# Expert blocks: four quarter-row gathers and 32x32 transposes on VectorE in place of one gather and TensorE transposes

## The chip, the cores and the metric

The kernel runs on one core of a Trainium2 chip. The metric is the device time of one execution in microseconds (us). Of the engines, PE is TensorE, DVE is VectorE, ACT is ScalarE, POOL is GpSimd and SP is SyncE, which here only issues DMAs.

## The reference

One layer: `x = x + conv_attention(ln(x))`, then `t = t + moe(ln(t))` over 4096 tokens of 512 channels. The change touches only the routed experts of the second half. Cut to what matters:

```python
topk_p, topk_i = jax.lax.top_k(router_probs, 6)          # 64 experts, 6 a token
expert_in = zeros((E, C + 1, D)).at[se, safe_slot].set(x_flat[st])   # rows sorted by expert
hg = jnp.einsum('ecd,efd->ecf', expert_in, w_gate)       # d = 512, f = 256
hu = jnp.einsum('ecd,efd->ecf', expert_in, w_up)
expert_out = jnp.einsum('ecf,edf->ecd', silu(hg) * hu, w_down)
```

All data is fp32.

## The kernel before

The program has five stages one after the other, each closed by a block end: layer norm and angle tables, qkv with convolution and rotary (to about 900 us), attention with routing (to about 1510 us), the expert blocks (`expert_blocks`, 1516 to 2802 us), and the shared expert with the combination of rows (`shared_and_combine`, to the end). Only the fourth stage is changed.

**Work of the expert stage.** The token numbers of each expert lie in `ids_d` in DRAM, cut into blocks of 128 tokens (P = 128). There are up to 256 blocks (NB), 216 of which are used with these inputs, and they are worked four to a turn (R = TURN = 4), so slot `s` of a turn has buffers of its own (`ids[s]`, `xg[s]`) and other tiles are double (`xT`, `ps_x`, `ps_u`). For block b:

1. POOL, `load_ids` (L1091): a DMA brings 128 token numbers from `ids_d` to `ids[s]`, one to a partition. It is issued two blocks ahead, and waits until the gather that last used this `ids[s]` has landed.
2. POOL, `fetch` (L1098): one indirect DMA gathers 128 rows of 2 KB from `tn_d` to `xg[s]`, token on partition. It waits until PE has turned block b-4, which frees `xg[s]`.
3. PE, `turn_x` (L1130): four transposes of 128x128 against the identity, into PSUM `ps_x`, so that channels lie on partitions.
4. DVE, `copy_x` (L1237): one copy of 128x512 from `ps_x` to `xT` in SBUF.
5. PE, `up` (L1146): four matmuls of 512 columns (gate and up weights beside each other), `ps_u <- xT, w`. Each fp32 matmul shows as two records.
6. ACT, `silu` (L1203), then DVE, `gated` (L1241): `h = silu(gate) * up`.
7. PE, `turn_h` (L1156), ACT, `copy_h` (L1198), PE, `down` (L1164) and ACT, `copy_y` (L1210) with the store of 128 rows to `rows_d`.

**The order is written out by hand**, and each engine works its list in order. In one step s, PE does turn_h(s-1), up(s), turn_x(s+1), down(s-1). DVE does gated(s), copy_x(s+1). ACT does copy_h(s-1), silu(s), copy_y(s-1). POOL does load_ids(s+2), fetch(s), and runs ahead of the others as far as its waits let it. SP loads the weights of each expert into one of four slots. `pipeline` (L988) runs a first turn, a loop over the middle turns, and a last turn on every engine.

Of the kernel before, what the change touches and what calls it, by code (L numbers as in the profile page):

```python
# [12 lines left out]
C = 512  # L13
# [51 lines left out]
def wait(eng, sem, value):  # L65

    if isinstance(value, int) and value <= 0:
        return
    eng.wait_ge(sem, value)
# [915 lines left out]
        self.later_turns = sb("later_turns", [1, 1], i32)  # L985


def pipeline(eng, width, count, first, step, last, link=None, links=0, last_turn=None):  # L988

    first()
    for s in range(1, width):
        step(0, s)
    with eng.Fori(1, count - 1) as j:
        if link is not None:
            link.enter(j, links)
        if last_turn is None:
            for s in range(width):
                step(j, s)  # L1000
        else:
            with eng.If(j < last_turn):
                for s in range(width):
                    step(j, s)
        if link is not None:
            link.leave(j, count - 2)
    if last_turn is None:
        last_turn = count - 1
    for s in range(width - 1):
        step(last_turn, s)  # L1010
    last(last_turn)


def expert_blocks(nc, experts, tn_d, ids_d, rows_d, k_sb, blocks, shared):
# [3 lines left out]

    UP, DOWN = CC * 2 * F, FC * C
    with ExitStack() as ctx:
        sb = lambda n, s, d=fp32: ctx.enter_context(nc.sbuf_tensor(n, s, d))
        sem = lambda n: ctx.enter_context(nc.semaphore("d_" + n))
        ps = lambda n: ctx.enter_context(nc.psum_tensor(n, [P, CH], fp32))
        w = sb("w", [P, W_SLOTS, UP + DOWN])
        zero = sb("zero", [P, C])
        ids = [sb(f"ids{s}", [P, 1], i32) for s in range(4)]
        xg = [sb(f"xg{s}", [P, C]) for s in range(4)]
        xT = [sb(f"xT{s}", [P, C]) for s in range(2)]  # L1030
        sg = [sb(f"sg{s}", [P, F]) for s in range(2)]
        h = [sb(f"h{s}", [P, F]) for s in range(2)]
        hT = [sb(f"hT{s}", [P, F]) for s in range(2)]
        y = [sb(f"y{s}", [P, C]) for s in range(4)]
        ps_x, ps_u, ps_h, ps_y = [[ps(f"{n}{s}") for s in range(2)] for n in ("ps_x", "ps_u", "ps_h", "ps_y")]
        ids_in, x_in, y_out = [[sem(f"{n}{s}") for s in range(4)] for n in ("ids_in", "x_in", "y_out")]
        w_in, zero_set, cleared = sem("w_in"), sem("zero_set"), sem("cleared")
        shared_in = [sem(f"shared_in{n}") for n in range(len(shared))]
        x_turned, x_copied, up_done, silu_done, h_done, h_turned, h_copied, down_done, y_copied = [
            sem(n) for n in ("x_turned", "x_copied", "up_done", "silu_done", "h_done", "h_turned", "h_copied", "down_done", "y_copied")]  # L1040
        passed, passed_pool, passed_act = sem("passed"), sem("passed_pool"), sem("passed_act")

        R = TURN
# [3 lines left out]
        with nc.Block() as block:  # L1047
# [35 lines left out]
            @block.gpsimd  # L1083
            def _(pool):
                def load_ids(j, i):

                    s = i % R
                    row = pool.value_load(blocks.row[0:1, bass.ds(R * j + i, 1)], min_val=0, max_val=SLOTS - P)
                    wait(pool, x_in[s], 16 * (j + i // R))
                    settled(pool, passed_pool)  # L1090
                    pool.dma_start(ids[s][:, :], ids_d[bass.ds(row, P), :]).then_inc(ids_in[s], 16)  # L1091

                def fetch(j, s):

                    pool.wait_ge(ids_in[s], 16 * j + 16)
                    wait(pool, x_turned, R * j + s - R + 1)
                    settled(pool, passed_pool)
                    nc.gpsimd.indirect_dma_start(out=xg[s][:, :], out_offset=None, in_=tn_d,  # L1098
                                                 in_offset=bass.IndirectOffsetOnAxis(ids[s][:, :], 0)).then_inc(x_in[s], 16)

                def step(j, s):
                    load_ids(j, s + 2)
                    fetch(j, s)

                last_turn = last_used(pool)
                load_ids(0, 0)
                load_ids(0, 1)
                for s in range(R):
                    step(0, s)
                with pool.Fori(1, TURNS - 1) as j:  # L1110
                    with pool.If(j < last_turn):
                        for s in range(R):
                            step(j, s)
                for s in range(R):
                    if s < R - 2:
                        load_ids(last_turn, s + 2)
                    fetch(last_turn, s)

            @block.tensor
            def _(pe):  # L1120
                ident = k_sb[:, K_ID:K_ID + P]

                def turn_x(j, i):
                    s = i % R
                    b = R * j + i
                    pe.wait_ge(x_in[s], 16 * (j + i // R + 1))
                    wait(pe, x_copied, b - 1)
                    for c in range(CC):
                        at = slice(c * P, (c + 1) * P)
                        last = nc.tensor.transpose(ps_x[i % 2][:, at], xg[s][:, at], ident)  # L1130
                    last.then_inc(x_turned, 1)

                def weights(b):

                    return pe.value_load(blocks.slot[0:1, bass.ds(b, 1)], min_val=0, max_val=W_SLOTS - 1)
# [3 lines left out]

                def up(j, s, expert, slot):  # L1140
                    b = R * j + s
                    pe.wait_ge(x_copied, b + 1)
                    pe.wait_ge(w_in, 16 * expert + 16)
                    wait(pe, h_done, b - 1)
                    for c in range(CC):
                        last = nc.tensor.matmul(ps_u[s % 2][:, :], xT[s % 2][:, c * P:(c + 1) * P], w[:, bass.ds(slot, 1), c * 2 * F:(c + 1) * 2 * F].rearrange("p a n -> p (a n)"),  # L1146
                                                start=c == 0, stop=c == CC - 1)
                    last.then_inc(up_done, 1)
# [17 lines left out]
                    last.then_inc(down_done, 1)  # L1166

                def first():
                    turn_x(0, 0)
                    up(0, 0, expert_of(0), weights(0))  # L1170
                    turn_x(0, 1)

                def step(j, s):

# [1 line left out]
                    expert, slot, slot_before = expert_of(b), weights(b), weights(b - 1)  # L1176
                    turn_h(j, s - 1)
                    up(j, s, expert, slot)
                    turn_x(j, s + 1)
                    down(j, s - 1, slot_before)  # L1180

                def last(j):
# [49 lines left out]

            @block.vector
            def _(dve):
                def copy_x(j, i):
                    dve.wait_ge(x_turned, R * j + i + 1)
                    nc.vector.tensor_copy(xT[i % 2][:, :], ps_x[i % 2][:, :]).then_inc(x_copied, 1)  # L1237

                def gated(j, s):
                    dve.wait_ge(silu_done, R * j + s + 1)  # L1240
                    nc.vector.tensor_tensor(h[s % 2][:, :], sg[s % 2][:, :], ps_u[s % 2][:, F:2 * F], ALU.mult).then_inc(h_done, 1)  # L1241

                def first():
                    copy_x(0, 0)
                    gated(0, 0)
                    copy_x(0, 1)

                def step(j, s):
                    gated(j, s)
                    copy_x(j, s + 1)  # L1250

                def last(j):
                    gated(j, R - 1)

                nc.vector.memset(zero[:, :], 0.0).then_inc(zero_set, 1)
                pipeline(dve, R, TURNS, first, step, last, last_turn=last_used(dve))


def shared_and_combine(nc, up, down, tn_d, x1_d, rows_d, out, k_sb, gates, experts_of, slots_of, starts):
# [281 lines left out]
def layout(x, L0_conv_pos, L0_conv_w_qkv, L0_conv_w_dw, L0_conv_b_dw, L0_conv_freqs, L0_conv_w_out, L0_conv_b_out,  # L1541
# [16 lines left out]
    gate, up = (np.asarray(w).reshape(2 * F, C).T for w in (L0_ffn_shared_w_gate, L0_ffn_shared_w_up))  # L1558
    sh_up = np.concatenate([chunks(gate), chunks(up)], 2)
    sh_down = chunks(np.asarray(L0_ffn_shared_w_down).transpose(0, 2, 1).reshape(2 * F, C))  # L1560
    wg, wu = (np.asarray(w).transpose(0, 2, 1).reshape(E, CC, P, F) for w in (L0_ffn_w_gate, L0_ffn_w_up))
    up_both = np.concatenate([wg, wu], 3).transpose(0, 2, 1, 3).reshape(E, P, CC * 2 * F)
    down = np.asarray(L0_ffn_w_down).transpose(0, 2, 1).reshape(E, FC, P, C).transpose(0, 2, 1, 3).reshape(E, P, FC * C)
    return {
# [19 lines left out]
```

## Time and profile before

| | us |
|---|---|
| median of 3 runs | 3179.8 |
| range of the runs | 3172.03 to 3186.11 |
| the profiled execution's own time | 3186.92 |
| its span, first to last instruction | 3185.3 |
| expert stage, first ids load to the last matmul's end | 1517.9 to 2802.4 |

The page gives for the whole span: PE busy 2693.6 us (85%), DVE 1654.3 us (52%), POOL 1209.8 us (38%), ACT 862.4 us (27%), mean granted TensorE clock 0.908 of full speed. These shares mix stages with different limits. To read what the change is worth, one looks at the rows of the expert stage: first the busy time of each engine in a stretch of it, then the order of instructions in one block, then the instructions that the change multiplies, wherever in the kernel the trace shows them in a row.

### The profile page before, as it was taken

How to read it: one execution, taken by the hardware profiler on the slowest of the kernel's cores; microseconds unless marked ns; L12 is line 12 of the kernel's file. 1: busy time of each engine (PE TensorE's matmuls, PEld its weight loads, DVE VectorE, ACT ScalarE, POOL GpSimd, SP SyncE). 2: the span in 40 equal slices, each digit the busy share in tenths (PEclk: the TensorE clock that was granted, in tenths of full speed). 3: DMA queues.
4: the chain of work that ended last, by engine and by line, in shares of the span. 5: the costliest groups of instructions: out<-in, count | busy, mean ns of one | idle time of the engine just before them, and what ended most of it. 6: DMA issues, size and time to landing. Idle time of an engine off the chain costs nothing. (4 is left out here: it accounts for less than half of the span.)

```text
span 3185.3 us, 39949 instructions
## 1 busy us (share of the span) xinstructions
PE 2693.6 (85%) x9851; PEld 1388.0 (44%) x9852; DVE 1654.3 (52%) x2663; ACT 862.4 (27%) x1895; POOL 1209.8 (38%) x1007
## 2 busy tenths in 40 slices
PE   6574664665488999985799999999999999989998
PEld 2232332233255666553344444444444444444443
DVE  7499999999147666767111111111111111147777
ACT  2331222222354444440122222222222222211111
POOL 5444665530014444447322222222222222135565
PEclk8897787787699888986899999999999999999999
DMA  3303022122633333311665444366445454556665
GB/s 123 99 20 66 33 56 72 43 66 76 184 115 109 109 109 109 109 60 40 227 209 198 145 152 152 131 205 211 149 148 190 155 185 160 192 179 211 210 215 187
DMA packets 173736, 430.67 MB, mean 135 GB/s; under 512 B 31955, under 2 KB 55763, under 8 KB 163156
## 3 DMA queue, kind: packets, MB, share of 16 engines
q1 hardware_dynamic: 92244, 257.40, 25.1%
q0 software_dynamic: 45696, 107.22, 11.8%
q10 hardware_dynamic: 35712, 65.03, 5.3%
q8 instruction: 42, 0.69, 0.1%
q14 instruction: 42, 0.34, 0.0%
HBM read 304.34 MB, written 125.21 MB: 135 GB/s over the span
## 5 line engine op out<-in xcount | busy, mean ns | idle before, releaser
L1146 PE MATMUL ps_u<-w,xT 128*128 x1728 | 782.2, 595 | 1.5 <-DVE xT L1237 1.5
L452 DVE SCALAR_TENSOR_TENSOR acc<-raw,tp,acc 128x4096 f32<-128x4096 f32 x96 | 632.6, 6599 | 37.2 <-ACT acc L407 34.2
L1241 DVE TENSOR_TENSOR h<-sg,ps_u 128x256 f32<-128x256 f32 x216 | 90.9, 421 | 1046.4 <-ACT sg L1203 1046.4
L1098 POOL DMA_INDIRECT xg<-tn_d,ids x216 | 215.4, 997 | 825.1 <-PE ps_x L1130 588.3
L1146 PEld LDWEIGHTS ps_u<-w,xT 128*128 128x128 f32 x1728 | 313.1, 191 | 315.2 <-issue 315.1
L1164 PE MATMUL ps_y<-w,hT 128*128 x864 | 406.6, 593 | 1.5 <-ACT hT L1198 1.5
L354 PE MATMUL ps_q<-xn,wt 128*128 128x512 f32 x768 | 333.6, 595 | 28.5 <-DMA tp<-in_taps 28.5
L1302 POOL DMA_INDIRECT got<-rows_d,place x192 | 210.4, 1096 | 201.8 <-DVE place L1433 142.9
L354 PEld LDWEIGHTS ps_q<-xn,wt 128*128 128x128 f32 x768 | 146.5, 191 | 212.9 <-issue 183.5
L1210 ACT ACTIVATE y<-ps_y 128x512 f32<-128x512 f32 x216 | 129.0, 597 | 387.7 <-PE ps_y L1164 387.7
L362 PE MATMUL ps_r<-acc,k_sb 128*128 128x512 f32 x128 | 77.1, 769 | 180.4 <-DVE acc L452 180.4
L938 POOL DMA_INDIRECT ids_d<-token,row_to x192 | 191.2, 996 | 54.8 <-issue 54.2
L1203 ACT ACTIVATE sg<-ps_u 128x256 f32<-128x256 f32 x216 | 82.7, 383 | 445.8 <-PE ps_u L1146 445.8
L1164 PEld LDWEIGHTS ps_y<-w,hT 128*128 128x128 f32 x864 | 147.4, 191 | 105.4 <-issue 105.4
L792 DVE CUSTOM_DVE_ANT_0 score<-ps_s,mask 128x308 f32<-128x308 f32 x256 | 112.4, 475 | 142.0 <-PE ps_s L639 115.7
L482 POOL TENSOR_TENSOR rot<-acc,cs 128x4096 f32<-128x4096 f32 x8 | 94.6, 11821 | 231.0 <-DVE acc L452 154.4
L1130 PEld LDWEIGHTS ps_x<-k_sb,xg 128*128 128x128 f32 x864 | 108.1, 141 | 142.6 <-issue 113.5
L751 ACT ACTIVATE probT<-ps_t 110x768 f32<-110x768 f32 x128 | 103.1, 806 | 205.3 <-PE ps_t L648 205.3
L1091 POOL DMA_DIRECT2D ids<-ids_d x216 | 118.8, 550 | 95.6 <-issue 57.4
L1237 DVE COPY xT<-ps_x 128x512 f32<-128x512 f32 x216 | 147.5, 683 | 14.4 <-PE ps_x L1130 14.4
L1130 PE MATMUL ps_x<-k_sb,xg 128*128 128x128 f32 x864 | 130.2, 273 | 28.2 <-DMA xg<-tn_d,ids 28.2
L1453 DVE SCALAR_TENSOR_TENSOR o<-got,gate,o 128x512 f32<-128x512 f32 x192 | 144.8, 754 | 13.7 <-DMA got<-rows_d,place 4.1
(185 smaller groups left out, 3483.9 us busy)
## 6 DMA issues: line engine op xcount, KB each, us to landing
w<-in_experts SPq DMA_DIRECT2D x64, 1536.0 KB, 8.3
rows_d<-y ACTq DMA_DIRECT2D x216, 256.0 KB, 3.1
qk_d<-rot SPq DMA_DIRECT2D x8, 2048.0 KB, 6.6
k<-qk_d SPq DMA_DIRECT2D x8, 1792.0 KB, 12.9
v<-v_win SPq DMA_DIRECT2D x64, 220.0 KB
rows_d<-zero SPq DMA_DIRECT2D x10, 1024.0 KB, 4.5
xc<-in_x SPq DMA_DIRECT2D x8, 1024.0 KB, 5.3
q<-qk_d SPq DMA_DIRECT2D x8, 1024.0 KB, 8.9
```

The source lines that it names most:

```text
L354: last = nc.tensor.matmul(ps_q[n % 4][:, :], wt[s][:, c, :], xn[:, c, n * CH:(n + 1) * CH], start=c == 0, stop=c == CC - 1)
L452: nc.vector.scalar_tensor_tensor(acc[s][:, :, :], raw[s][:, dy:dy + IMG, dx:dx + IMG], tp[s][:, t:t + 1], acc[s][:, :, :], ALU.mult, ALU.a ...
L938: nc.gpsimd.indirect_dma_start(out=ids_d, out_offset=bass.IndirectOffsetOnAxis(row_to[r % 2][:, c:c + 1], 0), in_=token[r % 2][:, :], in_o ...
L1091: pool.dma_start(ids[s][:, :], ids_d[bass.ds(row, P), :]).then_inc(ids_in[s], 16)
L1098: nc.gpsimd.indirect_dma_start(out=xg[s][:, :], out_offset=None, in_=tn_d, in_offset=bass.IndirectOffsetOnAxis(ids[s][:, :], 0)).then_inc( ...
L1130: last = nc.tensor.transpose(ps_x[i % 2][:, at], xg[s][:, at], ident)
L1146: last = nc.tensor.matmul(ps_u[s % 2][:, :], xT[s % 2][:, c * P:(c + 1) * P], w[:, bass.ds(slot, 1), c * 2 * F:(c + 1) * 2 * F].rearrange( ...
L1164: last = nc.tensor.matmul(ps_y[i % 2][:, :], hT[i % 2][:, c * P:(c + 1) * P], w[:, bass.ds(slot, 1), UP + c * C:UP + (c + 1) * C].rearrang ...
L1210: nc.scalar.activation(y[i % R][:, :], ps_y[i % 2][:, :], ACT.Copy).then_inc(y_copied, 1)
L1237: nc.vector.tensor_copy(xT[i % 2][:, :], ps_x[i % 2][:, :]).then_inc(x_copied, 1)
L1302: nc.gpsimd.indirect_dma_start(out=got[s][c][:, :], out_offset=None, in_=rows_d, in_offset=bass.IndirectOffsetOnAxis(place[s][:, c:c + 1], ...
L1453: add = nc.vector.scalar_tensor_tensor(o[s][:, :], got[s][c][:, :], gate[s][:, c:c + 1], o[s][:, :], ALU.mult, ALU.add)
```

## The change

What it does, part by part:

- The host reorders the input channels of the gate and up weights, so that chunk k, partition 32g + a holds channel 128g + 32k + a.
- `ids[s]` becomes 32 x 4: the same 128 token numbers, four to each of 32 partitions.
- DVE gets a new step `quarters(b)`: four `tensor_scalar` instructions on 32x4 numbers each, which write 4*id + g to partition group g of `quarter[s]`. It waits for the ids load and for the gathers that last used this `quarter[s]`. It stands between gated(s) and turn_x(s+1), for block s+3.
- `fetch` becomes four indirect DMAs, each of 128 pieces of 512 B (a quarter of a row), over `tn_d` seen as rows of 128 channels. It waits for `quarters` in place of the ids load.
- PE's four transposes of `turn_x`, their PSUM tiles `ps_x` and DVE's `copy_x` go. In their place DVE has one `transpose` of 128x512 in 32x32 squares, from `xg[s]` to `xT`, both in SBUF. It reads in order and writes with a step of four elements. It waits for the gathers and for up(b-2).
- `load_ids` waits for `quarters` of block b-4 in place of the gather of block b-4.
- PE's `up` waits for `x_turned` from DVE; `pipeline` gets a `closing` step so that the last turn asks for no blocks past the end.

```diff
+    Q = 32
+    QS = P // Q
-        ids = [sb(f"ids{s}", [P, 1], i32) for s in range(4)]
-        xg = [sb(f"xg{s}", [P, C]) for s in range(4)]
+        ids = [sb(f"ids{s}", [Q, QS], i32) for s in range(4)]
+        quarter = [sb(f"quarter{s}", [P, QS], i32) for s in range(4)]
+        xg = [sb(f"xg{s}", [P, QS, P]) for s in range(4)]
...
-                    wait(pool, x_in[s], 16 * (j + i // R))
+                    wait(pool, quartered, QS * (R * j + i - R + 1))
                     settled(pool, passed_pool)
-                    pool.dma_start(ids[s][:, :], ids_d[bass.ds(row, P), :]).then_inc(ids_in[s], 16)
+                    pool.dma_start(ids[s][:, :], ids_d[bass.ds(row, P), :].rearrange("(b f) a -> b (f a)", f=QS)).then_inc(ids_in[s], 16)
 
                 def fetch(j, s):
 
-                    pool.wait_ge(ids_in[s], 16 * j + 16)
+                    pool.wait_ge(quartered, QS * (R * j + s + 1))
                     wait(pool, x_turned, R * j + s - R + 1)
                     settled(pool, passed_pool)
-                    nc.gpsimd.indirect_dma_start(out=xg[s][:, :], out_offset=None, in_=tn_d,
-                                                 in_offset=bass.IndirectOffsetOnAxis(ids[s][:, :], 0)).then_inc(x_in[s], 16)
+                    for f in range(QS):
+                        nc.gpsimd.indirect_dma_start(out=xg[s][:, f, :], out_offset=None, in_=tn_d.rearrange("n (q c) -> (n q) c", q=QS),
+                                                     in_offset=bass.IndirectOffsetOnAxis(quarter[s][:, f:f + 1], 0)).then_inc(x_in[s], 16)
...
-                def turn_x(j, i):
-                    s = i % R
-                    b = R * j + i
-                    pe.wait_ge(x_in[s], 16 * (j + i // R + 1))
-                    wait(pe, x_copied, b - 1)
-                    for c in range(CC):
-                        at = slice(c * P, (c + 1) * P)
-                        last = nc.tensor.transpose(ps_x[i % 2][:, at], xg[s][:, at], ident)
-                    last.then_inc(x_turned, 1)
...
-                    pe.wait_ge(x_copied, b + 1)
+                    pe.wait_ge(x_turned, b + 1)
...
-                    turn_x(j, s + 1)
...
-                def copy_x(j, i):
-                    dve.wait_ge(x_turned, R * j + i + 1)
-                    nc.vector.tensor_copy(xT[i % 2][:, :], ps_x[i % 2][:, :]).then_inc(x_copied, 1)
+                def quarters(j, i):
+
+                    b = R * j + i
+                    dve.wait_ge(ids_in[i % R], 16 * (j + i // R + 1))
+                    wait(dve, x_in[i % R], 16 * QS * (j + i // R))
+                    for g in range(QS):
+                        nc.vector.tensor_scalar(quarter[i % R][g * Q:(g + 1) * Q, :], ids[i % R][:, :], float(QS), float(g), ALU.mult, ALU.add).then_inc(quartered, 1)
+
+                def turn_x(j, i):
+                    b = R * j + i
+                    dve.wait_ge(x_in[i % R], 16 * QS * (j + i // R + 1))
+                    wait(dve, up_done, b - 1)
+                    nc.vector.transpose(xT[i % 2][:, :].rearrange("p (k b f) -> p f k b", f=QS, b=Q),
+                                        xg[i % R][:, :, :].rearrange("p f (k a) -> p f k a", a=Q)).then_inc(x_turned, 1)
...
                 def first():
-                    copy_x(0, 0)
+                    for i in range(3):
+                        quarters(0, i)
+                    turn_x(0, 0)
                     gated(0, 0)
-                    copy_x(0, 1)
+                    quarters(0, 3)
+                    turn_x(0, 1)
 
                 def step(j, s):
                     gated(j, s)
-                    copy_x(j, s + 1)
+                    quarters(j, s + 3)
+                    turn_x(j, s + 1)
...
-    wg, wu = (np.asarray(w).transpose(0, 2, 1).reshape(E, CC, P, F) for w in (L0_ffn_w_gate, L0_ffn_w_up))
+    wg, wu = (np.asarray(w).transpose(0, 2, 1).reshape(E, 4, CC, 32, F).transpose(0, 2, 1, 3, 4).reshape(E, CC, P, F) for w in (L0_ffn_w_gate, L0_ffn_w_up))
```

## Rows read from the trace of the kernel before

**Rows 1.** Stretches of the expert and attention stages: length, busy us (instructions), PEclk, DMA.

```profile
core 0: us, PE busy (x) PEld busy (x) DVE busy (x) ACT busy (x) POOL busy (x), PEclk, DMA share, GB/s
2000.00:2200.00 200.00, 200.00 (x622) 97.96 (x621) 34.71 (x68) 47.11 (x104) 52.59 (x68) 1.00 0.55 185
...
1010.00:1500.00 490.00, 423.74 (x2661) 278.81 (x2659) 335.91 (x1198) 202.85 (x582) 242.93 (x265) 0.85 0.29 90
```

**Rows 2.** Groups by line, 1600 to 2762 us: count | busy us, mean ns | idle before.

```profile
L1146 PEld LDWEIGHTS ps_u<-w,xT 128*128 128x128 f32 x1600 | 288.4, 190 | 287.0 <-issue 286.9
L1098 POOL DMA_INDIRECT xg<-tn_d,ids x200 | 199.4, 997 | 793.0 <-PE ps_x L1130 569.7 <-issue 223.3
...
L1130 PE MATMUL ps_x<-k_sb,xg 128*128 128x128 f32 x800 | 120.1, 273 | 0.0
```

**Rows 3.** Timeline of one block: start us, us, instruction (idle before).

```profile
2004.22 3.60 PE L1146 MATMUL ps_u<-w,xT 128*128 x8
...
2007.66 0.60 PE L1130 MATMUL ps_x<-k_sb,xg 128*128 128x128 f32 x4
...
2007.86 0.38 ACT L1203 ACTIVATE sg<-ps_u 128x256 f32<-128x256 f32 x1 [1.95 <-PE ps_u L1146]
...
2008.10 1.88 PE L1164 MATMUL ps_y<-w,hT 128*128 x4
2008.28 0.42 DVE L1241 TENSOR_TENSOR h<-sg,ps_u 128x256 f32<-128x256 f32 x1 [4.71 <-ACT sg L1203]
...
2008.61 0.68 DVE L1237 COPY xT<-ps_x 128x512 f32<-128x512 f32 x1
...
2009.82 0.38 PE L1156 MATMUL ps_h<-k_sb,h 128*128 128x128 f32 x2
...
2010.03 3.60 PE L1146 MATMUL ps_u<-w,xT 128*128 x8
```

**Rows 4.** Timeline of POOL over three blocks of the expert stage.

```profile
2004.45 0.55 POOL L1091 DMA_DIRECT2D ids<-ids_d  x1 [0.19 <-issue]
2009.08 1.00 POOL L1098 DMA_INDIRECT xg<-tn_d,ids  x1 [4.08 <-PE ps_x L1130]
2010.19 0.55 POOL L1091 DMA_DIRECT2D ids<-ids_d  x1
...
2016.46 0.55 POOL L1091 DMA_DIRECT2D ids<-ids_d  x1 [0.59 <-issue]
```

**Rows 5.** Timeline of POOL at the start of the expert stage.

```profile
1523.50 1.02 POOL L1098 DMA_INDIRECT xg<-tn_d,ids  x1 [2.73 <-DMA ids<-ids_d]
...
1525.39 1.00 POOL L1098 DMA_INDIRECT xg<-tn_d,ids  x1 [0.30 <-issue]
```

**Rows 6.** Timeline of POOL, last stage, gathers one behind the other; DVE idle.

```profile
2813.47 0.95 POOL L1302 DMA_INDIRECT got<-rows_d,place  x1 [0.30 <-issue]
```

**Rows 7.** Timeline of DVE and POOL, last stage, gathers beside DVE's additions.

```profile
2911.96 4.69 DVE L1453 SCALAR_TENSOR_TENSOR o<-got,gate,o 128x512 f32<-128x512 f32 x6
...
2915.41 1.27 POOL L1302 DMA_INDIRECT got<-rows_d,place  x1 [0.30 <-issue]
```

**Rows 8.** Timeline of DVE: two small instructions, no wait between them.

```profile
2805.94 0.17 DVE L1424 COPY gate<-gates 128x6 f32<-128x6 f32 x1
2806.02 0.16 DVE L1425 COPY slot_<-slots_of 128x6 f32<-128x6 f32 x1
```

**Rows 9.** DVE's groups by form, whole kernel: busy us, mean ns | idle before.

```profile
L872 DVE TENSOR_REDUCE taken<-chosen 128x64 f32<-128x384 f32 x32 | 25.9, 810 | 1.1
...
L833 DVE TENSOR_REDUCE slot<-picked 128x6 f32<-128x384 f32 x32 | 17.7, 553 | 1.1
```

**Rows 10.** Timeline of PE: the last matmuls of the expert stage.

```profile
2793.33 3.69 PE L1146 MATMUL ps_u<-w,xT 128*128 x8
...
2800.45 1.98 PE L1164 MATMUL ps_y<-w,hT 128*128 x4 [1.49 <-ACT hT L1198]
```

**Rows 11.** DMA issues by line: count, median us from issue to landing.

```profile
xg<-tn_d,ids POOLq DMA_INDIRECT x216, 3.5
```

More of the change, by code:

```diff
@@ L985, in __init__, with pipeline @@
         self.later_turns = sb("later_turns", [1, 1], i32)
-def pipeline(eng, width, count, first, step, last, link=None, links=0, last_turn=None):
+def pipeline(eng, width, count, first, step, last, link=None, links=0, last_turn=None, closing=None):
     first()
@@ L1009, in pipeline @@
     for s in range(width - 1):
-        step(last_turn, s)
+        (closing or step)(last_turn, s)
     last(last_turn)
@@ L1034, in expert_blocks @@
         y = [sb(f"y{s}", [P, C]) for s in range(4)]
-        ps_x, ps_u, ps_h, ps_y = [[ps(f"{n}{s}") for s in range(2)] for n in ("ps_x", "ps_u", "ps_h", "ps_y")]
+        ps_u, ps_h, ps_y = [[ps(f"{n}{s}") for s in range(2)] for n in ("ps_u", "ps_h", "ps_y")]
         ids_in, x_in, y_out = [[sem(f"{n}{s}") for s in range(4)] for n in ("ids_in", "x_in", "y_out")]
@@ L1038, in expert_blocks @@
         shared_in = [sem(f"shared_in{n}") for n in range(len(shared))]
-        x_turned, x_copied, up_done, silu_done, h_done, h_turned, h_copied, down_done, y_copied = [
-            sem(n) for n in ("x_turned", "x_copied", "up_done", "silu_done", "h_done", "h_turned", "h_copied", "down_done", "y_copied")]
+        quartered, x_turned, up_done, silu_done, h_done, h_turned, h_copied, down_done, y_copied = [
+            sem(n) for n in ("quartered", "x_turned", "up_done", "silu_done", "h_done", "h_turned", "h_copied", "down_done", "y_copied")]
         passed, passed_pool, passed_act = sem("passed"), sem("passed_pool"), sem("passed_act")
@@ L1243, in first, with closing @@
                 def first():
-                    copy_x(0, 0)
+                    for i in range(3):
+                        quarters(0, i)
+                    turn_x(0, 0)
                     gated(0, 0)
-                    copy_x(0, 1)
+                    quarters(0, 3)
+                    turn_x(0, 1)
                 def step(j, s):
                     gated(j, s)
-                    copy_x(j, s + 1)
+                    quarters(j, s + 3)
+                    turn_x(j, s + 1)
+                def closing(j, s):
+                    gated(j, s)
+                    if s + 3 < R:
+                        quarters(j, s + 3)
+                    turn_x(j, s + 1)
                 def last(j):
@@ L1255, in _ @@
                 nc.vector.memset(zero[:, :], 0.0).then_inc(zero_set, 1)
-                pipeline(dve, R, TURNS, first, step, last, last_turn=last_used(dve))
+                pipeline(dve, R, TURNS, first, step, last, last_turn=last_used(dve), closing=closing)
 def shared_and_combine(nc, up, down, tn_d, x1_d, rows_d, out, k_sb, gates, experts_of, slots_of, starts):
```

2 lines of the change are left out of this document (removed).

## The prediction

> **What bounds the kernel now.** I read the page's slices first, then stretches of the expert stage, then the waits and one block in order of time. In 2000 to 2200 us PE is busy for 200.00 of 200 us at a granted clock of 1.00 (the full level, 2.4 GHz), while DVE works 35 us and POOL 53 us [rows 1]. So PE sets the pace, and only what leaves PE's list, or what becomes longer than it, counts. The gathers wait for PE: 569.7 us of POOL's idle time end with PE's turn of a block [rows 2].
>
> One block in order of time gives the terms [rows 3]. The period is 2010.03 - 2004.22 = 5.81 us. PE's shares, from start to start: up 3.44, turn_x 0.44, down 1.72, turn_h 0.21. The busy time of the transposes by line is larger, 120.1 us / 200 = 0.60 a block [rows 2], since records of pipelined matmuls overlap; what leaves the pace is the 0.44.
>
> **What goes.** PE's turn_x: 216 x 0.44 = 95 us, if nothing else became late. That would leave a period of 5.37 us and, with a later start (below), a gain of some 91 us. Also DVE's copy_x, 0.68 us, which stands beside PE's `down` and costs nothing now. The PSUM tiles that it frees change no wait that is late.
>
> **What POOL gets.** Today a block costs POOL one gather and one ids load, and the rest is waiting. Now four indirect DMAs stand in a row. Three lines show what one costs: 0.997 us here [rows 2], 0.95 in the last stage, and 0.30 us of gap ahead of each that follows another, with no wait on anybody [rows 6]. That the pieces are 512 B and not 2 KB does not shorten it as far as I can tell, since all of these have 128 offsets, and the instruction's time is that of making the requests. I take 1.00, this line's own. The ids load is 0.55, with 0.30 from it to the gather [rows 4, 5], and a gap ahead of it of 0.11 or 0.19, or 0.59 where the loop turns [rows 4]; over four blocks that is some 0.25 in the mean. POOL's period:
>
> 4 x 1.00 + 3 x 0.30 + 0.55 + 0.30 + 0.25 = **6.0 us** (5.99 with 0.997).
>
> This is more than 5.81 now and 5.37 that PE would need. The low end, with 0.95 a gather and 0.11 for the gap, is 3.80 + 0.90 + 0.55 + 0.30 + 0.11 = 5.66. The ids load has 32 pieces now instead of 128 and may get cheaper than 0.55; no row tells, at most it would vanish. The high end is a gather beside DVE's work, where 0.95 became 1.27 [rows 7]. Behind POOL's new wait for `quarters` stand all its later loads and gathers, so it matters if it bites. It should not: quarters(b) is done in step b-3, POOL reaches fetch(b) later than that when it is the slowest.
>
> **What DVE gets.** After up(s) ends at T, ACT's silu starts at T + 0.20 and gated at T + 0.62; the next DVE instruction could start at T + 0.95 (2008.61 - 2007.66) [rows 3]. In between now come four quarter instructions. Two small independent ones start 0.08 apart, each 0.16 to 0.17 long [rows 8], so four cost 0.32, or 0.68 if each waited for the one before. No row shows a DVE transpose. The nearest in size and sources is copy_x, 0.68 for 128x512 [rows 3]. The nearest in its step through memory is L872, a reduction of 384 elements read with a stride, 810 ns against 553 for the same reduction in order [rows 9]: 0.67 ns more an element, so 0.68 + 512 x 0.00067 = 1.02 us. The transpose writes every element 16 B from the last, so I take 1.02; it could be below 0.68 only if it moved more than one element in a cycle, and above 1.02 if steps on the writing side cost more. The handoff to PE I put at 0.04 (ACT to DVE, 2008.24 to 2008.28) and one exposed weight load, 0.19 [rows 2, 3]. The next up can start at T + 0.95 + 0.32 + 1.02 + 0.23 = T + 2.52, while PE, with down and turn_h, is ready at T + 1.93. DVE's loop has a period of 3.44 + 2.52 = **5.96 us** (5.62 with 0.68). So the DVE chain, which had slack, becomes as late as POOL; both of them lie above PE's 5.37.
>
> By the Trainium skill, SBUF — State Buffer, Door 1: The DMA port swizzle, SBUF has lines of 16 bytes, and each access that crosses to a new line pays. L872's row agrees on the reading side [rows 9]; no row here shows the writing side. By this rule the transpose would not be the 0.68 of a copy, and the sum would have its DVE loop near or above POOL's.
>
> **The sum**, with POOL at 5.99. The first gather was issued at 1523.50 [rows 5]; four quarter instructions ahead make that 1523.9. The last block's starts 215 x 5.99 = 1287.9 later, at 2811.8. Its fourth part is issued 3 x 1.30 = 3.9 later and lands after 3.5 [rows 11], at 2819.2. Transpose and handoff, 1.25, and up, 3.6: 2824.0. From the end of the last up, 2793.33 + 3.69 = 2797.02, to the end of the last matmul, 2802.43, it was 5.4 [rows 10]: 2829.4. The stage ended at 2802.4, so the change costs **+27 us**, and stages before and after it are untouched. The profiled execution took 3186.92, 7 us above the median; I add the difference to the median: 3179.8 + 27 = **3207 us**. With DVE at 5.96 the loop starts some 4.3 us later (0.4 for quarters, 3.9 for three more gathers), and 215 x 0.15 = 32 give +37, which is the same answer within its error; where both bounds are near, they add a little.
>
> **Rivals.**
> A. *Faster: POOL's row of requests is shorter than PE's old period.* With gathers at 0.95 [rows 6] and the short gap its period is 5.66, and with a transpose at 0.68 DVE's loop, 5.62, lets it be so: 4.3 - 215 x 0.15 = -28 us, 3152. It decides from a POOL period below 5.79 and a transpose below about 0.85. For it: the gathers of the last stage are at 0.95 whenever DVE rests. Against: the mean of this line's 200 is 1.00, and POOL is not short of time there. The floor of this side is 3180 - 91 = 3089.
> B. *Slower: the transpose is dearer than any strided row.* At 1.4 us the next up starts at T + 2.90, a period of 6.34, +4 + 215 x 0.53 = +118, 3298. It decides from about 1.05 us. By the Trainium skill's page above the crossing of a line costs at each element here, which is the way to this rival.
> C. *Slower: DVE's SBUF-to-SBUF work lengthens POOL's instructions.* Beside L1453 a gather took 1.27 in place of 0.95, +0.32 [rows 6, 7]. DVE's 0.42 + 0.32 + 1.02 = 1.8 us a block touch one or two of four gathers: +0.32 makes 216 x 0.32 = +69 on top of +27, 3276; two make 3345. Against it: gathers here run beside copy_x at 1.00 [rows 3, 4]. The Trainium skill (SBUF — State Buffer, SBUF: two separate sides) states that POOL cannot write a DMA's descriptors while DVE runs an instruction in a two-port mode, and that one with two SBUF inputs contends too; L1453 has two, and the trace agrees, while for the transpose no row tells.
> D. *The clock falls*, as PE now idles 0.6 us of each block. The attention stage shows a mean of 0.85 with PE busy for 424 of 490 us [rows 1]. At 0.85 the 5.37 us become 6.3, +70 on top of what PE needs: 4 + 215 x 0.51 = +114, 3294.
> That a gather in small pieces lands too late is no rival by itself: from gated(b-3), which frees fetch(b), to turn_x(b) there are two periods, 12 us, against 0.3 + 4.9 + 3.5 = 8.7.
>
> **How the numbers follow.** Forecast (POOL near 6.0, 3190 to 3235): 0.50. A: 0.20, half of it within 0.5% of before or near it. B: 0.12, C: 0.12, D: 0.06. A change under about 0.5%, 16 us, can't be told from none by a measurement of this kernel. Faster by more than that needs a period below about 5.71: 0.17. Between (5.71 to 5.86): 0.23, part from A and part from the low side of the forecast. Slower: 0.60. The range goes from A's 3152 to a little above B's 3298: 3150 to 3310; below it are 0.08, above it 0.09.
>
> **What would show it.** PE's idle time before `up` in the new trace ends with DVE's xT, some 0.5 us in each of 216 blocks, PE's busy share in the stage near 0.9 at a clock of 1.00. POOL is busy or in its gaps nearly all the time, and fetches no longer wait for the turn of an older block. Gathers of the expert line count 864 at 0.95 to 1.00, 0.30 apart. The transpose's mean says 0.7 or 1.0. If POOL still waits for a turn and PE is busy throughout, A is right. If POOL waits and DVE's chain is what up waits for, B. If the gathers' mean is 1.1 or more, C. The forecast fails above all if the spacing of four gathers to the same tile is not that of six in the last stage.

## The result, and the profile after

The changed kernel takes 3376.66 us in the median of 4 runs (3370.23 to 3403.81), against 3182.95 (3172.03 to 3198.36) for the kernel before beside it: a ratio of 1.0624, 95% interval 1.0561 to 1.0688. The forecast was 3207 with a range to 3310. The sign was right, the size was not: +194 us instead of +27.

The profiled execution took 3403.81 us, 217 more than that of before; part of that is the attention stage, which ended 18 us later there. The expert stage itself, from its first ids load to the end of its last matmul, took 3020.0 - 1536.3 = 1483.7 us, against 2802.4 - 1517.9 = 1284.5 before: +199 us, all of the change.

A stretch of the expert stage of the changed kernel (columns as in [rows 1]):

```profile
core 0: us, PE busy (x) PEld busy (x) DVE busy (x) ACT busy (x) POOL busy (x), PEclk, DMA share, GB/s
2200.00:2400.00 200.00, 166.85 (x417) 73.46 (x416) 62.29 (x180) 40.97 (x90) 129.46 (x149) 1.00 0.49 162
```

PE was busy for 200 of 200 us and now is for 167, at the same full clock. POOL went from 53 to 129 us, but is not full either. No engine is; the stage is set by a chain that runs through several of them. The groups by line, 1700 to 2700 us (as [rows 2]):

```profile
L1104 POOL DMA_INDIRECT xg<-tn_d,quarter x594 | 567.7, 956 | 349.5 <-DVE quarter L1234 205.0 <-issue 144.5
L1142 PE MATMUL ps_u<-w,xT 128*128 x1188 | 548.8, 605 | 163.5 <-DVE xT L1240 125.9 <-DMA w<-in_experts 37.6
L1240 DVE STREAM_TRANSPOSE xT<-xg 128x512 f32<-128x512 f32 x149 | 161.9, 1087 | 4.6
L1234 DVE TENSOR_SCALAR quarter<-ids 32x4 int32<-32x4 int32 x596 | 97.1, 163 | 14.1
```

PE's `up` now waits for DVE's xT, which it never did. (The 37.6 us put down to the weights' DMA have the same place in the block, ahead of `up` and behind the transpose: SP issues a load as soon as one of the four slots is free, so the one that lands there is for a later expert.) POOL waits for DVE's quarters (205.0 us in 143 places, 1.4 each). DVE waits for almost nothing ahead of its transposes, 4.6 us in 149: the gathers are in time. One block in order of time (as [rows 3]):

```profile
2102.05 3.69 PE L1142 MATMUL ps_u<-w,xT 128*128 x8 [1.14 <-DMA w<-in_experts]
...
2105.58 1.88 PE L1160 MATMUL ps_y<-w,hT 128*128 x4
2105.78 0.38 ACT L1196 ACTIVATE sg<-ps_u 128x256 f32<-128x256 f32 x1 [3.35 <-PE ps_u L1142]
2106.14 0.54 POOL L1096 DMA_DIRECT2D ids<-ids_d  x1
2106.20 0.42 DVE L1245 TENSOR_TENSOR h<-sg,ps_u 128x256 f32<-128x256 f32 x1 [4.51 <-ACT sg L1196]
2106.53 0.72 DVE L1234 TENSOR_SCALAR quarter<-ids 32x4 int32<-32x4 int32 x4
2107.29 1.09 DVE L1240 STREAM_TRANSPOSE xT<-xg 128x512 f32<-128x512 f32 x1
2107.30 0.38 PE L1152 MATMUL ps_h<-k_sb,h 128*128 128x128 f32 x2
...
2108.16 0.98 POOL L1104 DMA_INDIRECT xg<-tn_d,quarter  x1 [1.47 <-DVE quarter L1234]
...
2108.74 3.70 PE L1142 MATMUL ps_u<-w,xT 128*128 x8 [1.06 <-DVE xT L1240]
```

`up` began at 2102.05 and begins again at 2108.74: a period of 6.69 us, 5.81 before. It is one chain: up 3.53 (2102.05 to T = 2105.58), silu and gated to T + 0.95, four quarter instructions of 0.76, transpose 1.09 and a handoff of 0.36 to the next `up`. PE had finished turn_h a whole microsecond before (2107.30 + 0.38). One block in four, it seems where the loop turns, is 0.07 us longer between `up` and silu, and the quarters take 0.78 in the mean. The mean of the blocks from 1700 to 2500 us is 6.74. From the first `up` to the last it is 1458.8 us, against 1261.4 before: 197 of the 199. The other 2 lie in the later first `up`, 15.7 us behind the first ids load and not 14.1.

What POOL needs when nothing holds it shows at the start of the stage:

```profile
1542.26 1.03 POOL L1104 DMA_INDIRECT xg<-tn_d,quarter  x1 [3.10 <-DVE quarter L1234]
...
1546.12 0.94 POOL L1104 DMA_INDIRECT xg<-tn_d,quarter  x1 [0.30 <-issue]
1547.06 0.54 POOL L1096 DMA_DIRECT2D ids<-ids_d  x1
1547.91 0.99 POOL L1104 DMA_INDIRECT xg<-tn_d,quarter  x1 [0.30 <-issue]
...
1553.50 0.99 POOL L1104 DMA_INDIRECT xg<-tn_d,quarter  x1 [0.30 <-issue]
```

5.59 us from block to block, less than PE's old period, and not the 5.99 of the forecast.

### The profile page after: what moved, and what is told of

It is laid out like the page before. It is cut to its first block and busy times, and to the rows that moved or that the text cites. A ratio compares the mean times of both kernels' runs of the same rounds, so it can differ in the third digit from the quotient of the medians.

```text
span 3402.1 us, 39947 instructions
## 1 busy us (share of the span) xinstructions
PE 2676.0 (79%) x8987; PEld 1325.0 (39%) x8988; DVE 1883.1 (55%) x3527; ACT 863.6 (25%) x1895; POOL 1816.3 (53%) x1655
## 5 line engine op out<-in xcount | busy, mean ns | idle before, releaser
L1104 POOL DMA_INDIRECT xg<-tn_d,quarter x864 | 825.7, 956 | 516.4 <-DVE quarter L1234 308.2
L1142 PE MATMUL ps_u<-w,xT 128*128 x1728 | 805.4, 609 | 267.6 <-DVE xT L1240 210.8
L1160 PEld LDWEIGHTS ps_y<-w,hT 128*128 128x128 f32 x864 | 164.1, 190 | 207.9 <-issue 207.9
L1240 DVE STREAM_TRANSPOSE xT<-xg 128x512 f32<-128x512 f32 x216 | 234.8, 1087 | 14.5 <-DMA xg<-tn_d,quarter 7.9
L952 POOL COPY inv_wide<-inv 128x512 f32<-128x512 f32 x32 | 19.6, 614 | 296.8 <-DVE inv L800 296.8
L1234 DVE TENSOR_SCALAR quarter<-ids 32x4 int32<-32x4 int32 x864 | 140.8, 163 | 26.2 <-DMA ids<-ids_d 5.7
L745 ACT ACTIVATE prob<-score,low 128x308 f32<-128x308 f32 x256 | 137.6, 542 | 0.0
```

What stands on the lines that cost most here:

```text
L745: nc.scalar.activation(prob[m % 8][:, 0:KEYS], score[m % 4][:, :], ACT.Exp, bias=low[:, m % 8:m % 8 + 1], scale=-1.0, accum_out=total[T % ...
L1104: nc.gpsimd.indirect_dma_start(out=xg[s][:, f, :], out_offset=None, in_=tn_d.rearrange("n (q c) -> (n q) c", q=QS), in_offset=bass.Indirec ...
L1160: last = nc.tensor.matmul(ps_y[i % 2][:, :], hT[i % 2][:, c * P:(c + 1) * P], w[:, bass.ds(slot, 1), UP + c * C:UP + (c + 1) * C].rearrang ...
L1234: nc.vector.tensor_scalar(quarter[i % R][g * Q:(g + 1) * Q, :], ids[i % R][:, :], float(QS), float(g), ALU.mult, ALU.add).then_inc(quarter ...
L1240: nc.vector.transpose(xT[i % 2][:, :].rearrange("p (k b f) -> p f k b", f=QS, b=Q), xg[i % R][:, :, :].rearrange("p f (k a) -> p f k a", a ...
```

## The experiments

The theory: DVE's work between two `up`s is what is late, and POOL needs 5.59. The main rival: POOL's gathers, or their landing, are part of the pace.

**Quarters behind the transpose.**

```diff
                 def step(j, s):
                     gated(j, s)
-                    quarters(j, s + 3)
                     turn_x(j, s + 1)
+                    quarters(j, s + 3)
```

> DVE's step becomes gated, transpose, quarters in place of gated, quarters, transpose. Theory (the pace is the chain up, silu, gated, quarters, transpose, up of 6.69 us a block): the 0.76 us of quarters leave the chain, the period is 5.93, 216 x 0.76 = 164 us less than the changed kernel, some 3213 us. Rival (POOL sets the pace, its gathers wait for quarters and their landing is what the transpose waits for): quarters come later in each step, so no gain, 3377 us or a little more. The forecast's rival, POOL at 6.0 a block: 3228 us at best, with POOL never waiting.

Measured: 3240.15 us, ratio 1.0177 (1.0141 to 1.0213). The step gives back 137 of the 164 us. From 1700 to 2500 us the period is 5.95 in the median and 5.99 in the mean; one block in four takes 6.02, and three take 7.0.

```profile
2100.06 1.88 PE L1160 MATMUL ps_y<-w,hT 128*128 x4
...
2101.01 1.10 DVE L1240 STREAM_TRANSPOSE xT<-xg 128x512 f32<-128x512 f32 x1
...
2101.97 0.90 DVE L1234 TENSOR_SCALAR quarter<-ids 32x4 int32<-32x4 int32 x4
...
2102.50 3.69 PE L1142 MATMUL ps_u<-w,xT 128*128 x8 [0.34 <-DVE xT L1240]
```

The transpose starts at T + 0.95 and `up` at T + 2.44, beside the quarters. The rival by which later quarters bring no gain is out. The time, near the 3228 of "POOL at 6.0", can't alone decide on that one; the next run does.

**One part alone: the transpose, with one gather.** Here the kernel before keeps its ids load and its gather of whole rows.

```diff
                 def copy_x(j, i):
-                    dve.wait_ge(x_turned, R * j + i + 1)
-                    nc.vector.tensor_copy(xT[i % 2][:, :], ps_x[i % 2][:, :]).then_inc(x_copied, 1)
+                    b = R * j + i
+                    dve.wait_ge(x_in[i % R], 16 * (j + i // R + 1))
+                    wait(dve, up_done, b - 1)
+                    nc.vector.transpose(xT[i % 2][:, :].rearrange("p (k b f) -> p f k b", f=4, b=32),
+                                        xg[i % R][:, :].rearrange("p (f k a) -> p f k a", f=4, a=32)).then_inc(x_turned, 1)
```

> The kernel before with one part of the change: its ids load and its one gather of 2 KB rows stay, there are no quarters, and DVE's 32x32 transpose stands in place of PE's four transposes and the copy. Most channels then lie at the wrong partitions, so expert outputs are wrong; the work of PE is that of the changed kernel. Theory (DVE's chain alone): gated, transpose, handoff, a period of 5.93 and some 3210 us, the same as with quarters behind the transpose. Rival (POOL's four gathers are part of the pace there): this one is clearly faster than that one.

Measured: 3217.04 us, ratio 1.0114 (1.0074 to 1.0154), 0.6% below the version with four gathers. The groups by line, 1700 to 2700 us:

```profile
L1136 PE MATMUL ps_u<-w,xT 128*128 x1340 | 619.3, 605 | 56.2 <-DVE xT L1226 46.0 <-DMA w<-in_experts 10.2
L1098 POOL DMA_INDIRECT xg<-tn_d,ids x168 | 167.6, 997 | 662.7 <-DVE xT L1226 475.2 <-issue 187.5
L1226 DVE STREAM_TRANSPOSE xT<-xg 128x512 f32<-128x512 f32 x168 | 183.8, 1094 | 0.0
```

POOL stands idle for 663 of 1000 us ahead of its gathers, and the period is 5.95 in the median as with four gathers, and 5.97 in the mean. So the pace is DVE's, not POOL's, and taking four transposes off PE makes the kernel slower by itself.

Between the two profiled executions lie 24 us. The first `up` is 8 us later with four gathers, at 1541.3 and not 1533.4, most of which is the stage before. The other 16 lie between the first `up` and the last (1309.9 us against 1293.6). There, after 1545 us, DVE waits ahead of ten of its transposes for gathers that have not landed, 15.9 us in all; with one gather it never does. So four gathers cost something of their own once the chain is shorter, though they do not set the pace.

**Quarters and transpose ahead of gated.**

```diff
                 def step(j, s):
-                    gated(j, s)
                     quarters(j, s + 3)
                     turn_x(j, s + 1)
+                    gated(j, s)
```

> DVE's step becomes quarters, transpose, gated: both stand beside the up matmuls, when DVE is idle, and not between two of them. Theory (DVE's chain is the only thing that is late): what is next is POOL, which needs 5.59 us a block where it ran freely at the stage's start, then PE with 5.37. So a period of 5.6, 216 x 1.1 = 238 us less than the changed kernel, some 3140 us, below the kernel before by 1.3%. Rival (POOL needs the 6.0 us of the forecast): 3228 us. Rival (gathers land too late for a transpose that is asked for earlier): DVE's idle time ahead of the transpose ends with the gathers, and the time is above 3228.

Measured: 3142.36 us, ratio 0.9865 (0.9827 to 0.9902): a little faster than the kernel before, by 1.3%, and 234 us faster than the changed one, with the instructions of the changed one in another order. Groups, 1700 to 2700 us:

```profile
L1104 POOL DMA_INDIRECT xg<-tn_d,quarter x719 | 686.1, 954 | 218.8 <-issue 197.5 <-DVE quarter L1234 19.8 <-DVE xT L1240 1.5
L1142 PE MATMUL ps_u<-w,xT 128*128 x1438 | 657.1, 600 | 0.1
L1240 DVE STREAM_TRANSPOSE xT<-xg 128x512 f32<-128x512 f32 x180 | 198.7, 1104 | 285.5 <-DMA xg<-tn_d,quarter 283.9
```

One of the long blocks, in order of time:

```profile
2284.50 1.08 DVE L1240 STREAM_TRANSPOSE xT<-xg 128x512 f32<-128x512 f32 x1 [6.81 <-DMA xg<-tn_d,quarter]
...
2285.89 0.69 PE L1152 MATMUL ps_h<-k_sb,h 128*128 128x128 f32 x2 [3.05 <-DVE h L1245]
```

PE no longer waits for xT. POOL's idle time is the gap ahead of each gather and little else, so POOL is the pace: 5.57 us in the mean. DVE now waits for gathers, 284 us in all. Most blocks take PE its 5.37, and a few 6 to 12, in which a gather lands late, DVE stands ahead of its transpose, `gated` behind it is late, and PE stands ahead of turn_h; the mean is POOL's. POOL at 6.0 is refuted.

**The transpose's length: its order of writing.**

```diff
-                    nc.vector.transpose(xT[i % 2][:, :].rearrange("p (k b f) -> p f k b", f=QS, b=Q),
+                    nc.vector.transpose(xT[i % 2][:, :].rearrange("p (f k b) -> p f k b", f=QS, b=Q),
```

> The transpose writes its squares in order, without the step of 16 B between elements; the columns of each block then stand in another order than the reference needs, so tokens are mixed up in the output; the amount of work is the same. Theory (the step of the writes makes the transpose 1.09 us long): 0.68 us as a copy has, period 6.69 - 0.41 = 6.28, 3290 us. Rival (a transpose of fp32 takes this long in any order): 1.09 and 3377 us.

Measured: 3311.56 us, ratio 1.0411 (1.037 to 1.0452).

```profile
L1240 DVE STREAM_TRANSPOSE xT<-xg 128x512 f32<-128x512 f32 x216 | 153.7, 711 | 15.6 <-DMA xg<-tn_d,quarter 9.0
```

711 ns in place of 1087: writing with the step of 16 B costs the transpose 0.38 us. The period is 6.38 in the mean and not 6.28. The expectation started from one block's 6.69 where the mean is 6.74, and took 0.68 for the transpose; the row of quarters is also 0.02 longer in the mean, since in some blocks a gather now runs beside it. The handoff to `up` is 0.36 as before.

**A copy with the same step.**

```diff
-                    nc.vector.transpose(xT[i % 2][:, :].rearrange("p (k b f) -> p f k b", f=QS, b=Q),
-                                        xg[i % R][:, :, :].rearrange("p f (k a) -> p f k a", a=Q)).then_inc(x_turned, 1)
+                    nc.vector.tensor_copy(xT[i % 2][:, :].rearrange("p (k b f) -> p f k b", f=QS, b=Q),
+                                        xg[i % R][:, :, :].rearrange("p f (k a) -> p f k a", a=Q)).then_inc(x_turned, 1)
```

> The changed kernel with a plain copy in place of the transpose, the same reading and writing order; nothing is transposed, so expert outputs are wrong. Theory (the step of 16 B on the writing side costs the time, whatever the operation): 1.09 us as the transpose has, 3377 us. Rival (only the transposing array is slow with such a step): 0.7 us or less, a period of 6.3 or less and 3290 us or less.

Measured: 3287.3 us, ratio 1.0314 (1.0266 to 1.0362), the rival's number, at a period of 6.28.

```profile
L1240 DVE COPY xT<-xg 128x512 f32<-128x512 f32 x159 | 99.4, 625 | 4.9
```

A copy from SBUF with the same step takes 625 ns. No run shows this copy in order, so how much of its 625 is the step stays open; the theory as it was put, 1.09 for any operation, falls.

**The other part alone: four gathers, PE's transposes kept.** PE transposes the four slabs of `xg`, the copy from PSUM puts the columns in order, and quarters stand behind it; the weights are those of before.

```diff
+                    for f in range(QS):
+                        last = nc.tensor.transpose(ps_x[i % 2][:, f * P:(f + 1) * P], xg[s][:, f, :], ident)
...
+                    nc.vector.tensor_copy(xT[i % 2][:, :].rearrange("p (g b f) -> p f g b", f=QS, b=Q),
+                                          ps_x[i % 2][:, :].rearrange("p (f g b) -> p f g b", f=QS, b=Q)).then_inc(x_copied, 1)
```

> The other part of the change alone: quarters and four gathers stay, but PE transposes the four slabs into PSUM and DVE's copy puts the columns in order (a write step of 16 B), quarters behind it. Theory (POOL needs 5.59, the copy takes 1.1 us as the strided transpose does): DVE's loop is 3.44 + 0.95 + 1.1 + 0.36 = 5.85, near PE's own 5.81 to 5.9, so 3195 to 3215 us. The forecast's POOL at 6.0: 3225 us or more, with POOL never waiting.

Measured: 3249.05 us, ratio 1.0194 (1.0146 to 1.0242), above what either expected.

```profile
L1250 DVE COPY xT<-ps_x 128x512 f32<-128x512 f32 x216 | 230.3, 1066 | 12.0 <-PE ps_x L1135 10.5 <-issue 1.2
L1104 POOL DMA_INDIRECT xg<-tn_d,quarter x864 | 823.5, 953 | 387.6 <-issue 301.9 <-DVE quarter L1246 85.7
```

The copy from PSUM takes 1066 ns with the step, 0.68 us without [rows 3]. The period is 5.92 in most blocks, which is the DVE chain with the 0.36 handoff and an `up` of 3.54 in place of the 3.44 that the expectation had, and 6.04 in the mean: one block in four takes 6.0, and some 20 of 132 are longer, a few by over 1 us. POOL has time to spare here (it waits for quarters), so the excess is not its pace. In part it is gathers that land late: between 1700 and 2700 us the weight loads of turn_x wait for them in 16 places, 7.0 us in all. What else lengthens those blocks stays open.

**Why four small instructions take 0.76.** Two runs. First, only the last one touches the semaphore:

```diff
                     for g in range(QS):
-                        nc.vector.tensor_scalar(quarter[i % R][g * Q:(g + 1) * Q, :], ids[i % R][:, :], float(QS), float(g), ALU.mult, ALU.add).then_inc(quartered, 1)
+                        made = nc.vector.tensor_scalar(quarter[i % R][g * Q:(g + 1) * Q, :], ids[i % R][:, :], float(QS), float(g), ALU.mult, ALU.add)
+                    made.then_inc(quartered, QS)
```

> The changed kernel, but only the last of the four quarter instructions adds to its semaphore, by four. Theory (each increment makes the next instruction wait for the end of the one before, which is why they stand 0.19 us apart and not 0.08): the four take 0.35 us less, the period is 6.34 and the time 216 x 0.35 = 76 us less than the changed kernel, 3301 us. Rival (the spacing belongs to these instructions, increments or not): no change, 3377 us.

Measured: 3383.86 us, ratio 1.0617 (1.0557 to 1.0676), no change that the times can show; the row is 0.05 shorter and the mean period 6.68 in place of 6.74. Then all four write to the partition group that they read, 0 to 31, in columns of their own; three quarters of each gather then fetch the same piece of DRAM:

```diff
-                        nc.vector.tensor_scalar(quarter[i % R][g * Q:(g + 1) * Q, :], ids[i % R][:, :], float(QS), float(g), ALU.mult, ALU.add).then_inc(quartered, 1)
+                        nc.vector.tensor_scalar(quarter[i % R][0:Q, g * QS:(g + 1) * QS], ids[i % R][:, :], float(QS), float(g), ALU.mult, ALU.add).then_inc(quartered, 1)
```

> The changed kernel, but all four quarter instructions write to the first 32 partitions (other columns each), and the rest of the tile is zero, so three quarters of each gather fetch the same piece and expert outputs are wrong. Theory (a write to another group of partitions than the one read makes the next instruction wait for the end, which is why they stand 0.19 us apart): four take 0.3 us, the period is 6.3. Rival (the spacing belongs to any such instruction on 32x4 numbers): 0.7 to 0.8 us for four, as now.

Timelines, the first kernel's row and then the second's:

```profile
2104.14 0.68 DVE L1234 TENSOR_SCALAR quarter<-ids 32x4 int32<-32x4 int32 x4
```

```profile
2100.19 0.36 DVE L1234 TENSOR_SCALAR quarter<-ids 32x4 int32<-32x4 int32 x4
2100.47 1.07 DVE L1240 STREAM_TRANSPOSE xT<-xg 128x512 f32<-128x512 f32 x1
```

0.68 with one increment, 0.36 in one group of partitions, at 159 to 163 ns each in every case. Within one group the four start 0.07 apart, and the transpose 0.07 behind the last. In the changed kernel the first of the four starts 0.08 before gated ends, and each of the other three, and the transpose, some 0.03 after the end of the one before. The reading that fits all of these: an instruction whose output begins in another group of 32 partitions than the last output starts only when the one before has ended. That it is crossing from the group read to another one that counts would not explain the transpose, which reads and writes all partitions, unless such an instruction also holds up its follower; no run parts these two.

The second kernel's time, 3432.73 us in one run, says little: most of its pieces are the same piece of DRAM, and DVE waits 104.5 us for gathers that land late. But the median of its blocks from 1700 to 2500 us is 6.27, against 6.74, while from the first quarter to the transpose it is 0.28 in place of 0.76: what the row loses is what the period loses.

**Ids loads on ACT's queue.** With POOL as the pace of the good order, the next step is to take the ids load (0.54 and a gap of 0.30) off it. The three runs that follow all keep quarters and transpose ahead of gated.

```diff
+                def load_ids(j, i):
+                    s = i % R
+                    row = act.value_load(blocks.row[0:1, bass.ds(R * j + i, 1)], min_val=0, max_val=SLOTS - P)
+                    wait(act, quartered, QS * (R * j + i - R + 1))
+                    settled(act, passed_act)
+                    act.dma_start(ids[s][:, :], ids_d[bass.ds(row, P), :].rearrange("(b f) a -> b (f a)", f=QS)).then_inc(ids_in[s], 16)
...
                 def step(j, s):
+                    rest(j, s)
+                    load_ids(j, s + R)
```

(`rest` is the old step: copy_h, silu, copy_y.)

> As the version with quarters and transpose ahead of gated, and the ids loads are issued by ACT, four blocks ahead, instead of POOL. Theory (that version runs at POOL's pace of 5.56 us: four gathers 3.82, three gaps 0.90, ids load 0.54, gap 0.30): POOL falls to 4 x 1.25 = 5.0 us, PE with 5.37 is next, 216 x 0.19 = 41 us less than that version, some 3101 us. Rival (the gathers' landing, not POOL's issue, sets that pace): the period stays 5.56 and the time 3142 us. If PE at rest less often or ACT's longer list costs something, between the two.

Measured: 3560.68 us, ratio 1.1163 (1.1117 to 1.1209), a miss for both. In 1700 to 2700 us:

```profile
L1236 DVE TENSOR_SCALAR quarter<-ids 32x4 int32<-32x4 int32 x532 | 95.9, 180 | 575.8 <-DMA ids<-ids_d 563.2
```

I had put the load behind copy_y, which is after DVE already waits for it. DVE stands 563 of 1000 us, with PE's turn_h behind it, and the granted clock, 1.00 in the changed kernel, is 0.88 to 0.93 in stretches of 200 us. Moved ahead of silu:

```diff
                 def step(j, s):
-                    rest(j, s)
-                    load_ids(j, s + R)
+                    copy_h(j, s - 1)
+                    load_ids(j, s + R)
+                    silu(j, s)
+                    copy_y(j, s - 1)
```

> As the kernel with ids loads on ACT, but each stands ahead of silu(b) in place of behind copy_y(b-1): it is issued some 3 us before up(b) ends, and DVE asks for it behind gated(b), 4 us later, where in the version before it was issued after DVE already waited. Theory (that version was slow only because DVE waited for ids, 620 us in all, with PE waiting behind DVE; POOL's pace is 5.0 us now and PE's 5.37): some 3101 us. Rival (an ids load or its landing on ACT's queue is itself too slow): DVE still waits for ids, and the time stays above 3142.

Measured: 3137.26 us, ratio 0.984 (0.9807 to 0.9873). Most of the loss is gone, but not the 41 us more:

```profile
L1238 DVE TENSOR_SCALAR quarter<-ids 32x4 int32<-32x4 int32 x716 | 129.8, 181 | 219.9 <-DMA ids<-ids_d 198.9 <-issue 4.0
```

`up` starts 5.37 to 5.5 us apart in most blocks, and up to 6.7 where ids are late: one load issued at 2128.44 was waited for until 2135.14. So it is issued two blocks earlier:

```diff
-                    load_ids(j, s + R)
+                    load_ids(j, s + R + 2)
```

> As the kernel with the ids load ahead of silu(b), but it loads the numbers of block b+6 in place of b+4, so 14 us lie between issue and use, not 4. Theory (in the version before, DVE waited 221 us in 63 places for ids that took up to 7 us to land, and in two such places of the trace PE's next up came 5.8 to 6.1 us after the last and not 5.37): DVE no longer waits for ids, the period is PE's 5.37, 216 x 0.2 = 43 us less, some 3095 us. Rival (gathers land too late once POOL is not held, or PE's stalls have another cause): 3125 us or more, with DVE waiting ahead of the transpose.

Measured: 3109.13 us (3107.27 to 3113.37), ratio 0.9767 (0.9745 to 0.9789), the best of all.

```profile
core 0: us, PE busy (x) PEld busy (x) DVE busy (x) ACT busy (x) POOL busy (x), PEclk, DMA share, GB/s
1800.00:2000.00 200.00, 199.98 (x520) 91.28 (x519) 82.08 (x223) 50.44 (x111) 139.88 (x149) 1.00 0.49 160
```

PE is full again, at the full clock. The period is 5.37 where nothing is late and 5.40 in the mean of 1700 to 2500 us.

## Why the prediction was wrong, point by point

**What PE gains.** Right: PE's own period without its transposes is 5.37, shown in the last run. It was reached in none of the blocks of the changed kernel, as forecast.

**What POOL gets.** Wrong, and this was the term that carried the sum: "4 x 1.00 + 3 x 0.30 + 0.55 + 0.30 + 0.25 = 6.0". Free of waits it is 5.59. Only a gather behind an ids load takes 0.98 to 1.0, those behind a gather 0.94 to 0.95, so the 0.997 of [rows 2] held for one in four; and the gap ahead of the ids load, 0.25 in the mean, is gone: the load starts as the last gather ends (1546.12 + 0.94 = 1547.06). The sign named for it, POOL busy or in its gaps nearly all the time, did not show: POOL works 648 of 1000 us and waits 1.4 us in each block for quarters. The low end of the forecast, 5.66, came within 0.1; I chose the wrong one of two rows.

**What DVE gets.** The chain was set up as the runs show it, but mis-sized, 5.96 in place of 6.69, and so the path was wrong too: it was put beside POOL, where it stands 1.1 us above it. Four of its five terms were low:

| term | predicted | measured |
|---|---|---|
| up, start to start | 3.44 | 3.53 |
| silu and gated | 0.95 | 0.95 |
| four quarters | 0.32 | 0.76 |
| transpose | 1.02 | 1.09 |
| handoff | 0.23 | 0.36 |

The step that failed is "Two small independent ones start 0.08 apart ... so four cost 0.32, or 0.68 if each waited for the one before". It took [rows 8], two copies that begin at the same partition, for four writes that go from one group of partitions to the next, and set the 0.68, which is near the measured 0.76, aside. With 0.68 the DVE loop would have been 6.32 and the bound, and the answer 3294. This one term is 0.44 of the 0.73 us that were missing, and putting quarters elsewhere gave 137 us back. The longer `up` and handoff, 0.22 together, are what a chain pays that stalls ahead of `up`. A likely cause is that the first weight load of `up` is of xT and starts with it (2102.04, `up` at 2102.05) where a full PE has it done ahead; no run tests this. With the measured 6.69 the forecast's own sum gives 4.3 + 215 x 0.88 = +194 us, 3373, against 3377.

**The transpose.** Estimated from L872's stride, 1.02 against 1.09 measured, the closest of the unknown costs. That the step is the reason is shown for the transpose (0.711 in order) and for a copy from PSUM (0.683 and 1.066). By the Trainium skill, SBUF — State Buffer, Door 1: The DMA port swizzle, each access that crosses to a new line of 16 bytes pays; the transpose agrees. How much the copy from SBUF pays of its 0.625 no run shows.

**Gathers beside DVE's work (C).** Refuted: the gathers' mean is 0.953 to 0.956 in all orders, and 0.943 where no ids load stands between them. If anything DVE pays: a quarter instruction takes 163 ns in the mean where POOL waits, and 188 with quarters behind the transpose, where POOL issues gathers beside half of them. The Trainium skill (SBUF — State Buffer, SBUF: two separate sides) has POOL held up by a two-port instruction of DVE; no run here shows the transpose to be one, as in none did it lengthen a gather.

**The dearer transpose (B)** had the right mechanism, a DVE chain over PE's and POOL's pace, with the wrong instruction in it, and 3298 for its price. **The clock (D)** stayed at 1.00 from 1600 to 2700 us with PE busy for 167 of 200 us; only in the stage's first stretch, 1545 to 1600, was it 0.85, where the kernel before had 1.00. The +70 that the prediction names for it is in no sum; its +114 follows from its terms. **Landing of small pieces** was rightly no rival for the changed kernel, where DVE waited 4.6 us ahead of 149 transposes; with the shorter chain of the first experiment it cost some 16 us. **A, the faster case:** POOL's part of it came true, 5.59, and the transpose's did not, 1.09. Even a transpose of 0.711 left the chain at 6.38, because of the quarters in it; 5.57 us came only when DVE's work left the chain.

**The range** was too narrow above. It let one term at a time be dear and never summed the chain at its own upper ends: 3.44 + 0.95 + 0.68 + 1.02 + 0.23 = 6.32. That alone gives 3294, inside the range; what took the time past 3310 are the 0.37 us that the four terms were above even these, 0.09 in `up`, 0.08 in the quarters, 0.07 in the transpose and 0.13 in the handoff, 80 us in 215 blocks.

## What to carry to other kernels

When work moves from the engine that is full to one that is mostly idle, the place in the idle engine's order matters more than its busy time: here the same instructions gave 1.062 between two matmul groups and 0.987 beside one. Sum the whole chain from matmul to matmul at the upper end of every unknown term before trusting that an engine's total is the bound. And once the order is right, look at who issues the small loads ahead of the gathers, and how many blocks ahead: this took the time from 3142 to 3109 us.

## What the runs showed of the hardware that was not expected

- A row of four DVE instructions on 32x4 numbers takes 0.72 to 0.78 us when each writes to another group of 32 partitions (0.90 beside a gather), 0.68 when only the last increments a semaphore, and 0.36 when all stay in one group.
- An indirect DMA costs POOL the same for 512 B and for 2 KB a piece: 0.94 to 0.95 us behind another one, 0.98 to 1.0 behind a direct one, with 0.30 between two.
- A gather that has to wait for DVE starts some 0.9 us after DVE's end (2107.25 to 2108.16), where one that waits for nobody follows in 0.30.
- A DVE transpose of 128x512 fp32 takes 711 ns in order and 1087 with a write step of 16 B; a copy from PSUM 683 and 1066.
- A load of 512 B of ids, issued by ACT beside weight loads and gathers, was waited for, in one place, until 6.7 us after its issue.
